# Three chunks of statistics in the head, the router weights on a semaphore of their own, and out_b added by TensorE

### Which function is being tuned?

```python
def _L0_attn_ref(x, norm_gamma, norm_beta, in_w, in_b, dw_w, dw_b, log_decay, mix_w, mix_b, out_w, out_b):
    res = x
    mu = x.mean(-1, keepdims=True)
    var = x.var(-1, keepdims=True)
    xn = (x - mu) * jax.lax.rsqrt(var + 1e-05) * norm_gamma + norm_beta
    u = xn @ in_w + in_b
    g, v = jnp.split(u, 2, axis=-1)
    g = jax.nn.sigmoid(g)
    v = _causal_dwconv(v, dw_w, dw_b) + _ssm(v, log_decay, mix_w, mix_b)
    y = g * v @ out_w + out_b
    return res + y

def _L0_ffn_ref(x, Wr, Wg, Wu, Wd):
    flat_x = x.reshape(-1, C)
    logits = flat_x @ Wr
    top_vals, top_idx = jax.lax.top_k(logits, TOP_K)
    rw = jax.nn.softmax(top_vals.astype(jnp.float32), axis=-1).astype(x.dtype)
    combine = jnp.sum(rw[..., None] * jax.nn.one_hot(top_idx, NUM_EXPERTS, dtype=x.dtype), axis=1)
    g = jnp.einsum('nc,ech->neh', flat_x, Wg)
    u = jnp.einsum('nc,ech->neh', flat_x, Wu)
    h = jax.nn.silu(g) * u
    eo = jnp.einsum('neh,ehc->nec', h, Wd) * DEPTH_SCALE
    out = jnp.einsum('ne,nec->nc', combine, eo)
    return out.reshape(B, T, C)

xn = _layernorm(x, axis=-1)
s = _L0_attn_ref(xn, ...)
g = _silu(_L0_ffn_ref(xn, ...))
return x + s * g
```

### What does the change do?

In the head, the chunks of statistics become three of 12, 28 and 24 tiles (they were four of 12, 16, 20 and 16), and eight of the last chunk's tiles are read between the first choice of experts and the first placing, sixteen right after it. The order on VectorE becomes choose(1), statistics(2), scales(2), place(1). The router weights are loaded second of all, right behind the first block of x, and have a semaphore that the first product of logits waits for; TensorE no longer waits for the other parameters before its first transpose. The fifth block of x is loaded ahead of the parameters and mixer weights.

In the loop, out_b is no longer added by GpSimd. GpSimd builds once, in the head, `first_two` (rows 0 and 1 are ones, the others zero) and `bias_rows` (row 0 holds the high part of out_b, row 1 the low part, four times side by side, float32r), in six small operations. Each of the 16 output products begins with one more matmul, 128x128 by 128x512, that writes out_b to the whole bank, and the eight products behind it accumulate. VectorE's `s_out` waits for the scattered batch instead of for GpSimd's addition.

```diff
--- before.py
+++ after.py
@@ -107,7 +107,9 @@
         gated = sb("gated", [P, CB, T])
         blank_tiles = gated[:, :, :].rearrange("p c t -> p (c t)")[:, 0:BLANKS * REC] \
             .rearrange("p (j c) -> p j c", c=REC)
-        out_bias = sb("out_bias", [P, D])
+
+        bias_rows = sb("bias_rows", [P, S, D], F32R)
+        first_two = sb("first_two", [P, P], F32R)
         ident = sb("ident", [P, P])
         route_w = sb("route_w", [P, E])
         rows = sb("rows", [P, TOPK, NS], U32)
@@ -152,6 +154,7 @@
         inw_raw, mixw_raw = gates[:, 0:2 * H], gates[:, 2 * H:2 * H + CB * H]
         outw_raw = acc[:, 2 * T:2 * T + CB * D]
         inw_scaled = z[:, :]
+        out_bias, bias_lo = (acc[:, 2 * T + n * D:2 * T + (n + 1) * D] for n in (2, 3))
         xn_t = [vpad[:, 0, 0:T], vpad[:, 1, 0:T]]
         tri_r = sb("tri_r", [P, 2, P], F32R)
         tri, ones_r = tri_r[:, 0, :], tri_r[:, 1, :]
@@ -205,11 +208,12 @@
         logits = [banks[UP], banks[MC], banks[MA]]
         assert NS * E <= 512
 
-        CHUNKS = ((0, 12), (12, 16), (28, 20), (48, 16))
+        CHUNKS = ((0, 12), (12, 28), (40, 24))
         STEP = 2 * S
         NORM_STEPS = NS // STEP
 
         s_params = sem("params_loaded")
+        s_rw = sem("router_weights_loaded")
         s_mixraw = sem("mixer_weights_loaded")
         s_x = [sem(f"x_loaded_{n}") for n in range(NORM_STEPS)]
         s_const = sem("constants_built")
@@ -279,7 +283,7 @@
         s_yl = sem("state_lo")
         s_mx = sem("mix_product")
         s_gv = sem("gated_sum")
-        s_bias = sem("out_bias_added")
+        s_bias = sem("bias_rows_steps")
         s_o = sem("out_product")
         s_s = sem("s_ready")
 
@@ -315,7 +319,7 @@
                 if self.n:
                     self.engine.wait_ge(self.counter, self.n)
 
-        WEIGHT_STEPS = 6
+        WEIGHT_STEPS, BIAS_STEPS = 6, 6
 
         def experts_schedule(fori, step):
 
@@ -413,10 +417,11 @@
                 sp.dma_start(sorted_x[E * CAP:].rearrange("(j p) c -> p j c", p=P),
                              blank_tiles).then_inc(s_empty, 16)
 
-            for n in range(4):
+            load_x(0)
+            sp.dma_start(route_w[:, :], w_route).then_inc(s_rw, 16)
+            for n in range(1, 5):
                 load_x(n)
-            for dst, src in ((route_w[:, :], w_route),
-                             (gamma_c, gamma.rearrange("(p a) -> p a", a=1)),
+            for dst, src in ((gamma_c, gamma.rearrange("(p a) -> p a", a=1)),
                              (beta_c, beta.rearrange("(p a) -> p a", a=1)),
                              (inb_c, in_b.rearrange("(c p) -> p c", p=P)),
                              (dww_c.rearrange("p (c k) -> p c k", c=CB),
@@ -424,7 +429,7 @@
                              (dwb_c, dw_b.rearrange("(c p) -> p c", p=P)),
                              (mixb_c, mix_b.rearrange("(c p) -> p c", p=P)),
                              (ld_c, log_decay.rearrange("(c p) -> p c", p=P)),
-                             (out_bias[:, :], out_b.rearrange("(a d) -> a d", a=1)
+                             (out_bias, out_b.rearrange("(a d) -> a d", a=1)
                               .to_broadcast([P, D]))):
                 with nc.allow_non_contiguous_dma(reason="a few small parameters"):
                     sp.dma_start(dst, src).then_inc(s_params, 16)
@@ -433,7 +438,7 @@
                          mix_w.rearrange("(c p) n -> p c n", p=P)).then_inc(s_mixraw, 16)
             sp.dma_start(outw_raw.rearrange("p (c n) -> p c n", c=CB),
                          out_w.rearrange("(c p) n -> p c n", p=P)).then_inc(s_mixraw, 16)
-            for n in range(4, NORM_STEPS):
+            for n in range(5, NORM_STEPS):
                 load_x(n)
             for e in range(E):
                 load_expert(e)
@@ -570,7 +575,7 @@
 
             step = Linked(pool, s_mws)
             pool.wait_ge(s_mixraw, 16 * 3)
-            pool.wait_ge(s_params, 16 * 9)
+            pool.wait_ge(s_params, 16 * 8)
             step(nc.gpsimd.tensor_scalar(out=inw_scaled, in0=inw_raw, scalar1=gamma_c,
                                          scalar2=None, op0=ALU.mult))
             step(nc.gpsimd.tensor_scalar(out=outw[:, :, :].rearrange("p c n -> p (c n)"),
@@ -581,6 +586,22 @@
                 step(nc.gpsimd.tensor_tensor(out=w[:, 1], in0=raw, in1=w[:, 0].bitcast(F32),
                                              op=ALU.subtract))
             assert step.n == WEIGHT_STEPS
+            bias = Linked(pool, s_bias)
+            bias(nc.gpsimd.tensor_tensor(out=first_two[:, :], in0=ident[:, 0:1]
+                                         .to_broadcast([P, P]), in1=ident[:, 1:2]
+                                         .to_broadcast([P, P]), op=ALU.add), wait=False)
+            bias(nc.gpsimd.tensor_copy(bias_rows[:, 0, :], out_bias))
+            bias(nc.gpsimd.tensor_tensor(out=bias_lo, in0=out_bias,
+                                         in1=bias_rows[:, 0, :].bitcast(F32), op=ALU.subtract))
+            bias(nc.gpsimd.tensor_scalar(out=bias_lo, in0=bias_lo, scalar1=ident[:, 1:2],
+                                         scalar2=None, op0=ALU.mult), wait=False)
+            bias(nc.gpsimd.tensor_scalar(out=out_bias, in0=bias_rows[:, 0, :].bitcast(F32),
+                                         scalar1=ident[:, 0:1], scalar2=None, op0=ALU.mult))
+            bias(nc.gpsimd.tensor_tensor(
+                out=bias_rows[:, :, :], in0=out_bias.rearrange("p (a d) -> p a d", a=1)
+                .to_broadcast([P, S, D]), in1=bias_lo.rearrange("p (a d) -> p a d", a=1)
+                .to_broadcast([P, S, D]), op=ALU.add))
+            assert bias.n == BIAS_STEPS
 
             def stage_placed(s):
                 pool.wait_ge(s_to, 6)
@@ -616,16 +637,6 @@
                 pool.wait_ge(s_sc[b % 2], 16 * TOPK * S * (b // 2 + 1))
                 pool.sem_inc(s_scb, 1)
 
-            def add_out_bias(b):
-
-                pool.wait_ge(s_scb, b + 1)
-                pool.wait_ge(s_z, S * (b + 1))
-                v = x_of(b)
-                nc.gpsimd.tensor_tensor(out=v, in0=v, in1=out_bias[:, :]
-                                        .rearrange("p (j d) -> p j d", j=1)
-                                        .to_broadcast([P, S, D]), op=ALU.add
-                                        ).then_inc(s_bias, 1)
-
             def scatter_y(q):
                 if q >= 2:
                     pool.wait_ge(s_ys[q % 2], 16 * QT * (q // 2))
@@ -661,8 +672,6 @@
                 for n in range(done, rows_by(q)):
                     scatter(n)
                 done = max(done, rows_by(q))
-                if q % 2 == 1 and q // 2 < B:
-                    add_out_bias(q // 2)
                 scatter_y(q)
                 b = 2 * (q - FIN_QUAD)
                 if 0 <= b - 2 < FIN_IN:
@@ -721,7 +730,7 @@
             normalise(0)
             turned(0, 2)
             keep_turned(2)
-            act.wait_ge(s_params, 16 * 9)
+            act.wait_ge(s_params, 16 * 8)
             act.activation(decay_c, ld_c, ACT.Sigmoid).then_inc(s_dec, 1)
             normalise(3)
             turned(3, 4)
@@ -771,6 +780,7 @@
                     act.wait_ge(s_yl, 2 * b + c - 1)
                 else:
                     act.wait_ge(s_mw, 1)
+                    act.wait_ge(s_bias, BIAS_STEPS)
                 act.activation(vpad[:, c, PAD:PAD + T], banks[MA + c][:, :], ACT.Identity,
                                bias=bias_c[:, CB + c:CB + c + 1]).then_inc(s_ve, 1)
 
@@ -928,7 +938,9 @@
             def statistics(c, read=0):
                 a, n = CHUNKS[c]
                 at_ = slice(a, a + n)
-                read_tiles(a + read, a + n)
+                if read < n:
+                    read_tiles(a + read, a + n)
+                norm.wait()
                 V.tensor_tensor(out=mean[:, at_], in0=stats[:, at_, 1], in1=stats[:, at_, 4],
                                 op=ALU.add)
                 V.tensor_tensor(out=apart[:, at_], in0=stats[:, at_, 1], in1=stats[:, at_, 4],
@@ -1222,7 +1234,7 @@
 
             def mixer_constants():
                 step = Linked(dve, s_prep)
-                dve.wait_ge(s_params, 16 * 9)
+                dve.wait_ge(s_params, 16 * 8)
                 dve.wait_ge(s_bmm, 1)
                 step(V.tensor_tensor(out=bias_c, in0=inb_c, in1=banks[MB][:, 0:4], op=ALU.add))
                 step(V.tensor_tensor(out=addb_c, in0=dwb_c, in1=mixb_c, op=ALU.add))
@@ -1239,15 +1251,16 @@
             scales(0)
             statistics(1)
             scales(1)
-            read_tiles(CHUNKS[2][0], CHUNKS[2][0] + 12)
+
+            first, end = CHUNKS[2][0], CHUNKS[2][0] + CHUNKS[2][1]
             choose_all(0)
+            read_tiles(first, first + 8)
             place_all(0)
-            statistics(2, 12)
+            read_tiles(first + 8, end)
+            choose_all(1)
+            statistics(2, CHUNKS[2][1])
             scales(2)
-            choose_all(1)
             place_all(1)
```

(15 more changed lines are left out.)

### Where does the old version spend its time?

The page is one execution under the profiler, slowest core; times in us unless marked ns, Lnnn a source line. Parts: engine busy times, 40 slices in busy tenths (PEclk is TensorE's granted clock), DMA queues, the critical chain, the costliest instruction groups (busy, mean ns, idle before and its releaser), DMA issues.

```text
span 623.6 us, 13947 instructions
## 1 busy us (share of the span) xinstructions
PE 566.3 (91%) x3477; PEld 490.3 (79%) x3478; DVE 509.6 (82%) x1155; ACT 390.9 (63%) x874; POOL 370.2 (59%) x336
## 2 busy tenths in 40 slices
PE   0976999999999999999999999999999999989850
PEld 0876788887888788878888888888889898878740
DVE  7779788888888888888877878787878799998825
ACT  2877567666666666656667666666666676746422
POOL 2377678777778777887775434243434346575850
PEclk9999999999999999999999999999999999999995
DMA  8991321212222212222221111111111424454546
GB/s 189 328 284 54 81 71 58 65 55 65 62 66 59 69 51 71 59 65 67 71 57 44 37 35 38 35 35 34 34 34 35 170 74 140 126 162 139 155 145 202
DMA packets 66642, 56.43 MB, mean 90 GB/s; under 512 B 10032, under 2 KB 57520, under 8 KB 66592
## 3 DMA queue, kind: packets, MB, share of 16 engines
q1 hardware_dynamic: 57920, 37.69, 22.4%
q0 software_dynamic: 8672, 18.13, 8.7%
HBM read 33.00 MB, written 22.78 MB: 89 GB/s over the span
## 4 chain that ended last, share of the span: by engine, by line
PE 59%; DVE 14%; POOL 9%; issue 9%; ACT 4%; DMA 2%; SPq 2%; POOLq 0%; DVEq 0%; ACTq 0%
PE bank L1664 12%; PE bank L1475 11%; PE bank L1477 10%; PE bank L1476 10%; PE bank L1654 6%; POOL y_tok L635 4%; PE bank L1593 4%; DVE acc_gates L1291 3%; POOL y L644 3%; POOL y L651 2%; DVE work L1429 2%; ACT xn L682 2%; PE bank L1623 2%; PE bank L1493 1%; DVE vpad L1298 1%
## 5 line engine op out<-in xcount | busy, mean ns | idle before, releaser
L635 POOL DMA_INDIRECT y_tok<-work,to_row x135 | 157.4, 1166 | 142.4 <-ACT work L839 117.4
L597 POOL DMA_INDIRECT sorted_x<-xn,rows x128 | 139.9, 1093 | 49.7 <-issue 37.5
L1291 DVE SCALAR_TENSOR_TENSOR acc_gates<-vpad,params,acc_gates 128x512 f32<-128x512 f32 (+1 forms) x192 | 163.8, 853 | 1.1
L1664 PE MATMUL bank<-dn_w,hid_t 128*128 x1080 | 143.0, 275 | 0.7 <-ACT work L839 0.7
L1664 PEld LDWEIGHTS bank<-dn_w,hid_t 128*128 128x128 f32 x1080 | 131.2, 192 | 1.2 <-issue 0.9
L1475 PE MATMUL bank<-gu_w,xhl 128*128 x270 | 121.4, 450 | 6.4 <-DVE work L1429 4.5
L872 ACT ACTIVATE hid_t<-bank 128x512 f32<-128x512 f32 x135 | 80.4, 596 | 70.4 <-PE bank L1654 69.8
L1477 PE MATMUL bank<-gu_w,xhl 128*128 x270 | 107.2, 397 | 0.0
L1476 PE MATMUL bank<-gu_w,xhl 128*128 x270 | 107.1, 397 | 0.0
L1429 DVE TENSOR_TENSOR work<-work,bank 128x512 f32<-128x512 f32 x135 | 92.3, 683 | 16.2 <-ACT work L865 7.6
L865 ACT ACTIVATE work<-bank 128x512 f32<-128x512 f32 x135 | 80.5, 596 | 13.5 <-PE bank L1477 9.6
(11 more groups left out here) (164 smaller groups left out, 897.0 us busy)
## 6 DMA issues: line engine op xcount, KB each, us to landing
work<-sorted_x SPq DMA_DIRECT2D x135, 66.5 KB, 2.0
y<-y_tok SPq DMA_DIRECT2D x12, 512.0 KB, 5.8
xn<-in_L_attn_x_dram SPq DMA_DIRECT2D x8, 512.0 KB, 6.8
y<-in_L_attn_x_dram SPq DMA_DIRECT2D x16, 256.0 KB, 3.5
out_dram<-y SPq DMA_DIRECT2D x12, 256.0 KB, 2.4
y_tok<-work,to_row POOLq DMA_INDIRECT x135
gu_w<-in_L_ffn_Wg_dram SPq DMA_DIRECT2D x8, 256.0 KB, 7.0
gu_w<-in_L_ffn_Wu_dram SPq DMA_DIRECT2D x8, 256.0 KB, 6.6
```

Of the source, the lines that this page charges most:

```text
L597: pool.indirect_dma_start(sorted_x, bass.IndirectOffsetOnAxis(ap=rows[:, k, t:t + 1], axis=0), records[:, t, :], None).then_inc(s_sc[b % 2 ...
L635: pool.indirect_dma_start(y_tok, bass.IndirectOffsetOnAxis(ap=to_row[:, t:t + 1], axis=0), y_ring[:, t % RING * D:(t % RING + 1) * D], Non ...
L1291: V.scalar_tensor_tensor(out=a, in0=vpad[:, c, k:k + T], scalar=dww_c[:, c * K + k:c * K + k + 1], in1=a, op0=ALU.mult, op1=ALU.add).then_ ...
L1664: last = mm(banks[YP][:, 0:D], hid_t[:, par, n * P:(n + 1) * P], dn_w[:, bass.ds(w + n * D, D)], start=(n == 0), stop=(n == HB - 1))
```

### How fast was the old version?

| | before |
|---|---|
| median of 3 runs | 625.63 us |
| profiled execution, its own time | 625.36 us |
| its span in the trace | 623.6 us |
| TensorE (PE) busy | 566.3 us, 91% |
| VectorE (DVE) busy | 509.6 us, 82% |
| ScalarE (ACT) busy | 390.9 us, 63% |
| GpSimd (POOL) busy | 370.2 us, 59% |
| TensorE in the chain that ended last | 59% of the span |
| mean granted TensorE clock | 0.985 of full speed |

### Did it help?

The edit cost 0.51% of the run time.

The changed kernel takes 628.31 us (median of 5 runs, 627.71 to 629.72) against 625.58 us for the kernel before on the same chip (5 runs, 624.2 to 625.81). The ratio is 1.0051, with a 95% interval from 1.0034 to 1.0067: slower by half a per cent. Its profiled execution spans 626.5 us against 623.6.

The account below looks back on a forecast made before the run. TensorE was taken to bound the expert loop. 625.6 + 3.7 (matmuls) - 1.2 (additions) - 0.7 (head) = 627.4 us, set to 627.2 as some addition may fill idle slots; range 624.0 to 629.6 us.

Parts of the forecast that it names:

- slower as the likeliest of the three: Chances for the whole kernel: faster 0.22, within 0.3% 0.36, slower 0.42.
- the head: Before the loop: TensorE starts earlier, but two paths hardly move; 0.7 us of gain counted.
- GpSimd's additions: In the loop GpSimd loses 16 additions of about 1.2 us; 1.2 us of gain counted, late in the loop only.
- The matmuls: In the loop's 16 output products, one more matmul of 0.23 us each: 3.7 us more, nearly all on the path.
- most of them fill its idle time: In the loop, most of GpSimd's 16 additions fill its idle time; only late does the chain run through GpSimd.
- The prediction's 1.2 us: Late in the loop: gain from the dropped additions, not their 2 to 3 us, since TensorE works until about 601 us.
- the larger second chunk ends its scales at about 21.2 by my count of its operations, so no gain: In the head: batch 3's normalising began at 21.25, scales end at about 21.2, so the first placing gains nothing.
- the second choice of experts come some 4 us earlier: In the head, the second choice was to come some 4 us earlier, with two paths hardly moving.
- The scatters and the low parts: Low parts of expert weights move into the first stage's 24 scatters and may slow some, as the one of 1.97 us.

### Why was the prediction right, and where its steps were wrong?

The prediction gave 627.2 us, from 624.0 to 629.6, with slower as the likeliest of the three; the kernel took 628.31 us against 625.58. The time was right by luck: two of its terms, the head and GpSimd's additions, were wrong by 5 to 6 us each in opposite directions. The main cause of the outcome is that the head delays the expert loop by 5.45 us, while the loop, with the new matmuls in it, gives some 2.5 us of that back.

**The matmuls: right.** The prediction took 16 x 0.23 = 3.7 us, all on TensorE's path. The trace after has 0.24 us for each in the chain of waits, and the time by which the steps fall behind grows by 0.24 us an iteration. With the matmuls instead of nothing the kernel took 622.54 us against 618.08: 4.5 us, of which 3.8 are the matmuls. The rest came behind the last step and is unexplained; the preparation of the rows on GpSimd made the first gate product 0.57 us later, but that was gone one step on.

**GpSimd's additions: the wrong step is "most of them fill its idle time".** They did lie in GpSimd's idle time, and cost 6.9 us all the same, not 1.2: with out_b left out and nothing in the place of the additions the kernel took 618.08 us against 624.98. The prediction looked at the engine that lost the work and not at the one beside it. Three small VectorE instructions with two inputs in SBUF that met an addition took 1.16 to 1.57 us instead of 0.15 to 0.3. Up to about 305 us VectorE also carries the late choices and tables, so it had no slack to make up a microsecond, and some steps later TensorE waited for the hidden product that VectorE owed it. With a memset of about 1 us in the place of each addition the kernel took 617.72 us, so it was the addition's reading of SBUF and not GpSimd's time: 1.52 us beside an addition and 0.28 beside a memset for the same VectorE instruction. This is what the Trainium skill, "SBUF — State Buffer", section "Who interferes with whom", states: a VectorE instruction with two SBUF inputs contends with a GpSimd instruction that reads SBUF, and not with one that only writes it. The runs agree. With the additions left out the steps gain 4.9 us net between 131 and 323 us and 1.8 us between 506 us and the last step. The prediction's 1.2 us had the late part alone, a little small, and named GpSimd's own time for it; the kernel with the memsets gained the same 1.8 us there, so that this isn't borne out either, though the memset was shorter than the late additions (0.98 against 1.65 us).

**The head: the wrong step is "the larger second chunk ends its scales at about 21.2 by my count of its operations, so no gain".** The scales ended at 25.74 us, and so the head lost where it was to be neutral. Of the 7.1 us by which they came later than before (18.66), 2.3 are the 12 more tiles, which the prediction counted. What it missed are two others: 1.4 us of a later start, since VectorE waited 1.62 us for the second block of x behind the router weights, and most of the 3.3 us of the small operations behind the tiles, which took 7.69 instead of 4.38 us (some 0.4 us of that is their larger size). These met GpSimd's preparation of the mixer weights. Timeline of GpSimd in the changed kernel, and then of VectorE:

```profile
22.41 1.26 POOL L586 TENSOR_TENSOR inw<-z,inw 128x512 fp32r<-128x512 f32 x1
23.74 0.61 POOL L585 CAST mixw<-acc_gates 128x512 fp32r<-128x512 f32 x1
24.43 1.26 POOL L586 TENSOR_TENSOR mixw<-acc_gates,mixw 128x512 fp32r<-128x512 f32 x1
```

```profile
22.43 1.31 DVE L926 SCALAR_TENSOR_TENSOR y<-y 128x56 f32<-128x56 f32 x1
23.78 0.65 DVE L928 SCALAR_TENSOR_TENSOR y<-y 128x56 f32<-128x56 f32 x1
24.46 1.28 DVE L967 TENSOR_TENSOR y<-y 128x28 f32<-128x28 f32 x1
```

Each VectorE operation begins with one of GpSimd's and ends with it; the same lines take 0.2 us a little earlier. Before the change GpSimd did this work between 16.6 and 23.1 us, mostly while VectorE read whole tiles or waited for logits. The slack of 2.6 us that batch 3 had (its scales were ready at 18.66 and ScalarE came at 21.25) covered only a part, and 4.5 us were left. No run moved GpSimd's work away, so its share rests on these coinciding rows. Nor did the second choice of experts come some 4 us earlier, as the prediction had it: it began at 40.47 us instead of 36.74. With 16 tiles in the second chunk and 36 in the third, batch 3 was normalised at 20.8 us again, but the loop began no earlier and the kernel still took 627.95 us, since the tiles of the last batches then came late. The chunks alone, with the loads as before, cost 6.4 us (631.16 against 624.77), and the whole head 4.5 us (629.47 against 624.98).

**The scatters and the low parts: seen, and too lightly taken.** The prediction said that the low parts of the expert weights might slow some scatters, and gave it no number. Four of the first stage's 24 scatters took 1.96 or 1.97 us instead of 0.96; before the change it was one. With the 4.6 us of the later first scatter that makes the 7.6 us by which the stage was through later (73.50 against 65.92). TensorE's start had some slack against that path: the loop began 5.45 us late.

**The sum.** By step 4 the loop is 5.9 us late, the matmuls up to the last step add 15 x 0.24 = 3.6 us, and the steps give back 6.4 us net, which makes the +3.0 us of the last step (the start of its silu). It is +3.3 at the last scatter of y (606.37 against 603.08), +2.9 in the spans, as the load of the scattered rows behind it took 5.11 instead of 5.62 us, and +2.7 in the medians. The head's part alone made the kernel 4.5 us slower, the matmuls in the place of the additions alone 2.4 us faster.

**Left open.** That the low parts cause the doubled scatters is read from their coinciding in all traces, and wasn't tried by taking the low parts away. The match isn't perfect: before the change one scatter inside that stretch took 1.06 us (at 65.92), and a scatter of y at 583.77 in the changed kernel took 1.97 us, beside other two-input operations of VectorE. Which of the two changes to the loads gives the 1.7 us wasn't tried, nor the new loads with the old chunks.

### What carries over to other kernels?

Work on GpSimd isn't free because GpSimd is idle: look for VectorE instructions beside it that take longer than their own kind elsewhere, above all where VectorE has no slack, and price the work by those. Before small operations are moved or merged, look at what the neighbour engine does in the time they move to; a count of their durations holds only where the neighbour is quiet. And where a loop's start has two paths of nearly the same length, mending one, as with 16 tiles in the second chunk, may only show the other.

### What did the runs show of the hardware that was not expected?

- Sixteen additions of 1.2 us on GpSimd cost the kernel 6.9 us, and sixteen memsets of 1.0 us in their place nothing (617.72 against 618.08 us).
- A VectorE instruction of 128x4 elements took 1.57 us beside such an addition, as long as one of 128x128 (1.52 us): both ended when the addition did.
- Not only operations with two inputs in SBUF were long beside GpSimd's: with the chunks alone changed, a multiplication by a constant of 128x28 on VectorE, with one input, took 1.28 us beside a subtraction of two SBUF tiles of 1.26 us on GpSimd, where this form takes 0.18.
- A memset on GpSimd left VectorE's operations with two inputs alone, but a copy of 128x128 on VectorE took 0.79 us beside it, where the same form took 0.27 us at 200.10 us in the kernel before.
- The other way round, four indirect DMA instructions in a row on GpSimd took 1.96 or 1.97 us each instead of 0.96 inside a row of VectorE operations of 128x1024 with two SBUF inputs (1.21 us each). The Trainium skill, "SBUF — State Buffer", section "Who interferes with whom", infers that such operations leave the generation of descriptors alone; these traces speak against that, though by coinciding rows only.
